# The causal mask of an attention kernel, moved from a TensorE product into VectorE's maximum

### What does this kernel compute?

```python
q = x @ Wqa @ Wqb                              # 16 heads of 128 + 64 (rotary)
ckv = x @ Wkva
compressed, k_pe = (ckv[..., :64], ckv[..., 64:])
kv = compressed @ Wkvb
scores = jnp.einsum('bhnd,bhmd->bhnm', qf, kf) * scale
causal = jnp.tril(jnp.ones((n, n), dtype=bool))
scores = jnp.where(causal, scores, jnp.finfo(scores.dtype).min)
attn = jax.nn.softmax(scores, axis=-1)
out = jnp.einsum('bhnm,bhmd->bhnd', attn, v)
...
x = x + _L0_attn_ref(_layernorm(x, axis=-1), ...)
x = x + _L0_ffn_ref(_layernorm(x, axis=-1), ...)
```

### What was edited?

The mask product and its two bf16 operands are taken out. VectorE's maximum becomes one instruction with two inputs, the scores in PSUM and a row of N = 1024 mask columns in SBUF (zero except for the last 128). It adds them, multiplies by -1, writes the result over the scores in PSUM, and puts the minimum of each row into nmax. The exponential reads the negated scores with scale -1. The mask is loaded at the start of attention instead of in the preparation, and statistics of the preparation's norm share one buffer.

```diff
-        mask = sb("mask", [P, P])
-        stats, aggr = sb("stats", [P, 2, NT, 6]), sb("aggr", [P, 2, NT, 2])
+        stats, aggr = sb("stats", [P, NT, 6]), sb("aggr", [P, 2, NT, 2])
-            sp.dma_start(mask[:], ins["mask"]).then_inc(tables_loaded, 16)
-            dve.wait_ge(tables_loaded, 48)
-            nc.vector.tensor_copy(t.ident_b[:], t.ident[:])
-            nc.vector.tensor_copy(t.mask_b[:], mask[:])
+            dve.wait_ge(tables_loaded, 32)
...
+        lrep, ones, mask = sb("lrep", [P, 4, P]), sb("ones", [P, 1]), sb("mask_row", [P, N])
...
             load_wq(0)
+            sp.dma_start(mask[:, N - P:N], ins["mask"]).then_inc(mask_loaded, 16)
...
-                                diag = e == off + w
                                 last = mm(nc, sps[:, at + s:at + e], q[:, a, tok], kt[:, s - off:e - off],
-                                          k == 0 and kk == 0, k == 1 and not diag)
-                    mm(nc, sps[:, at + off + w - P:at + off + w], t.ident_b[:], t.mask_b[:], False, True)\
-                        .then_inc(s_ready, 1)
+                                          k == 0 and kk == 0, k == 1)
+                    last.then_inc(s_ready, 1)
...
                     nc.scalar.activation(probs[c][:, c * (r % 2), a, off:off + w], sps[:, at:at + w], ACT.Exp,
-                                         bias=nmax[:, c, a, j:j + 1], scale=1.0,
+                                         bias=nmax[:, c, a, j:j + 1], scale=-1.0,
                                          accum_out=lsum[:, c, a, j:j + 1]).then_inc(e_done, 1)
...
-                    nc.vector.tensor_reduce(out=nmax[:, c, a, j:j + 1], in_=sps[:, at:at + PW[c][j]],
-                                            axis=AX.X, op=ALU.max, negate=True).then_inc(m_ready, 1)
+                    s = sps[:, at:at + PW[c][j]]
+                    nc.vector.tensor_tensor_reduce(out=s, in0=s, in1=mask[:, N - PW[c][j]:N], scale=-1.0, scalar=3.0e38,
+                                                   op0=ALU.add, op1=ALU.min, accum_out=nmax[:, c, a, j:j + 1])\
+                        .then_inc(m_ready, 1)
...
+                if r == BODIES[0]:
+                    nc.vector.memset(mask[:, 0:N - P], 0.0)
+                    dve.wait_ge(mask_loaded, 16)
```

More of the change, by code:

```diff
@@ L329, in norm_stats @@
                 for i in range(NT):
-                    nc.vector.bn_stats(stats[:, b % 2, i, :], xb[:, b % 2, i, :]).then_inc(st1, 1)
+                    nc.vector.bn_stats(stats[:, i, :], xb[:, b % 2, i, :]).then_inc(st1, 1)
                 vector_waits(nc, spot_v, st1, NT * b + NT)
                 for i in range(NT):
-                    nc.vector.bn_aggr(aggr[:, b % 2, i, :], stats[:, b % 2, i, :]).then_inc(st2, 1)
+                    nc.vector.bn_aggr(aggr[:, b % 2, i, :], stats[:, i, :]).then_inc(st2, 1)
                 dve.wait_ge(st2, NT * b + NT)
@@ L464, in attention @@
         nmax, lsum, linv = sb("nmax", [P, 2, 2, 4]), sb("lsum", [P, 2, 2, 4]), sb("linv", [P, 2, 2, 4])
-        lrep, ones = sb("lrep", [P, 4, P]), sb("ones", [P, 1])
+        lrep, ones, mask = sb("lrep", [P, 4, P]), sb("ones", [P, 1]), sb("mask_row", [P, N])
         linv_b = sb("linv_b", [P, 2, QC])
@@ L475, in attention @@
         acc_loaded = [sem("x_first_half_loaded"), sem("x_second_half_loaded")]
-        x2_stored = sem("x2_stored")
+        x2_stored, mask_loaded = sem("x2_stored"), sem("mask_loaded")
         q_ps, q_rot, q_add, q_high, q_split = (sem("q_ps"), sem("q_rotated"), sem("q_added"), sem("q_high"),
@@ L1621, in sb @@
                 return at.enter_context(nc.sbuf_tensor(name, shape, dt))
-            t.ident_b, t.mask_b = sb("ident_b", [P, P], BF16), sb("mask_b", [P, P], BF16)
             t.cosT, t.sinT = sb("cosT", [P, N]), sb("sinT", [64, N])
```

### What did one profiled run look like?

How to read it: one execution, slowest core, us unless ns; L and a number is a source line. 1 busy time by engine, 2 the same in 40 slices (tenths; PEclk the granted TensorE clock), 3 DMA queues, 4 the chain that set the end, 5 groups by cost and what they waited for, 6 DMA issues and landing times. The chain is left out here.

```text
span 1928.0 us, 33080 instructions
## 1 busy us (share of the span) xinstructions
PE 1800.3 (93%) x12036; PEld 1435.6 (74%) x12036; DVE 1151.6 (60%) x2290; ACT 981.0 (51%) x2291; POOL 581.6 (30%) x482
## 2 busy tenths in 40 slices
PE   4648999999999999999999999999599999999998
PEld 3436777777777777777777777777388888888887
DVE  4526667666766767676676767666544545454543
ACT  2426566566656656666666666665233333333332
POOL 5344334343433434343343434332011101110100
PEclk8769999999999999999999999999799999999999
DMA  8030000001200000200000100000400000000000
GB/s 230 33 147 17 9 9 10 17 10 34 75 10 9 10 18 23 77 18 9 10 9 31 39 10 18 9 1 12 137 1 23 1 22 23 22 1 23 12 12 12
DMA packets 39852, 57.53 MB, mean 30 GB/s; under 512 B 4624, under 2 KB 32592, under 8 KB 39184
## 3 DMA queue, kind: packets, MB, share of 16 engines
q1 hardware_dynamic: 39696, 55.42, 9.0%
HBM read 40.21 MB, written 15.20 MB: 29 GB/s over the span
## 5 line engine op out<-in xcount | busy, mean ns | idle before, releaser
L821 ACT ACTIVATE probs<-aps,nmax 128x256 f32<-128x256 f32 (+7 forms) x512 | 378.5, 741 | 294.4 <-DVE nmax L862 294.1
L862 DVE TENSOR_REDUCE nmax<-aps 128x1 f32<-128x256 f32 (+7 forms) x512 | 380.7, 754 | 240.0 <-PE aps L42 237.1
L761 PE MATMUL aps<-ident,probs 128*128 128x128 f32 x2304 | 322.4, 274 | 0.4 <-DVE pT L884 0.3
L42 PE MATMUL aps<-kTh,qh 128*128 128x512 f32 (+3 forms) x768 | 303.2, 395 | 7.2 <-ACT probs L821 4.7
L761 PEld LDWEIGHTS aps<-ident,probs 128*128 128x128 f32 x2304 | 256.5, 141 | 20.3 <-issue 7.3
L42 PE MATMUL aps<-pT,v 128*64 128x512 f32 (+3 forms) x1536 | 268.9, 492 | 0.8 <-DVE pT L884 0.8
L42 PE MATMUL aps<-kTl,qh 128*128 128x512 f32 (+3 forms) x768 | 257.6, 343 | 0.0
L832 ACT COPY pT<-aps 128x512 f32<-128x512 f32 (+3 forms) x448 | 209.4, 479 | 62.3 <-PE aps L761 53.4
L42 PE MATMUL aps<-kTh,ql 128*128 128x512 f32 (+3 forms) x768 | 221.8, 343 | 0.0
L926 POOL TENSOR_TENSOR rot<-rot 64x512 f32<-64x512 f32 x128 | 163.5, 1277 | 184.4 <-DVE rot L874 184.4
L42 PEld LDWEIGHTS aps<-pT,v 128*64 128x64 f32 x1536 | 101.9, 136 | 139.6 <-issue 124.9
(11 more groups left out here) (182 smaller groups left out, 3232.9 us busy)
## 6 DMA issues: line engine op xcount, KB each, us to landing
wqs<-wq_scratch SPq DMA_DIRECT2D x32, 384.0 KB, 3.0
xb<-in_x SPq DMA_DIRECT2D x4, 1024.0 KB, 8.2
acc<-in_x SPq DMA_DIRECT2D x8, 512.0 KB, 3.9
x_scratch<-acc SPq DMA_DIRECT2D x8, 512.0 KB, 2.9
x<-x_scratch SPq DMA_DIRECT2D x8, 512.0 KB, 3.9
out<-x SPq DMA_DIRECT2D x7, 512.0 KB, 3.0
wq_scratch<-wq_all SPq DMA_DIRECT2D x8, 384.0 KB, 4.9
keys_scratch<-stage SPq DMA_DIRECT2D x2, 1536.0 KB, 5.1
```

The costliest lines, as they stand in the source:

```text
L42: return nc.tensor.matmul(out, lhsT, rhs, start=start, stop=stop, skip_group_check=True)
L761: last = nc.tensor.transpose(tps[:, TS.index(x) % 3, j * P:(j + 1) * P], probs[c][:, c * (pair % 2), a, off:off + P], t.ident[:])
L821: nc.scalar.activation(probs[c][:, c * (r % 2), a, off:off + w], sps[:, at:at + w], ACT.Exp, bias=nmax[:, c, a, j:j + 1], scale=1.0, accum ...
L862: nc.vector.tensor_reduce(out=nmax[:, c, a, j:j + 1], in_=sps[:, at:at + PW[c][j]], axis=AX.X, op=ALU.max, negate=True).then_inc(m_ready, 1)
```

### What were the times without the change?

| | kernel before |
|---|---|
| profiled execution, its own time | 1929.84 us |
| its span | 1928.0 us |
| busy: TensorE / VectorE / ScalarE / GpSimd | 1800.3 / 1151.6 / 981.0 / 581.6 us |
| 150 to 700 us: TensorE / VectorE / ScalarE busy, of 550 us | 545.57 / 375.71 / 341.71 us |
| 150 to 700 us: granted clock | 1.00 |
| 1450 to 1928 us (experts): TensorE / VectorE busy, of 478 us | 452.85 / 221.34 us |
| mask products: number, median duration | 512, 230 ns |
| their weight loads: number, median duration | 512, 96 ns |

### What did the forecast say?

The prediction took TensorE to set the pace in the attention loop. Removing 512 mask products gives 51 us, waits take back 13 us, leaving a gain of 38 us: 1,893 us, range 1,874 to 1,924 us.

### Faster or slower?

Run time went down by 2.1%.

The changed kernel took 1887.78 us (median of 4 runs, 1887.14 to 1890.02) beside 1929.49 us for the kernel before: ratio 0.9786, 95% interval 0.9773 to 0.9798, or 41.7 us less.

A forecast was written before the change was run, and what follows sets the result against it.

The forecast's parts named there:

- TensorE's queue in the attention loop: Attention loop: TensorE sets the pace, busy 545.57 of 550 us; removing 512 mask products gives 51 us.
- What one mask product costs: TensorE, per score tile: 0.13 us before a product of the same kind, 0.07 us before transposes or the values product.
- VectorE's instruction: VectorE, attention loop: reading the mask and writing back should cost little beside the reduction's 691 ns for 512 columns.
- The readout of the minimum: VectorE: the maximum may need a small instruction of its own, 0.1 to 0.2 us per tile, 50 to 100 us.
- The waits: Attention loop: TensorE waits for the chain over VectorE; 0.4 us per pair, 13 us in all, taken back.
- the slack of 0.24 us: Exponential's end at 769.58 to the score tile reusing its bank at 769.82; said to shrink on both sides.
- The way to the other side: VectorE's combined instruction needs twice the reduction's time per element, over 300 us more; about 1,965 us; chance of slower 0.12.

### Why was the prediction right?

The time came from where it was forecast: TensorE's queue in the attention loop. The prediction said 1,893 us (1,874 to 1,924); the kernel took 1887.78 us, 41.7 us less than before where 37 us had been forecast. Two terms of its sum were too large, and one reading behind them failed.

- **Main cause.** TensorE's queue in the attention loop is busy all the time (600.00 of 600 us from 700 to 1300 us before the change), and 512 mask products were taken out of it, which gives 48 us. With the product gone and the old reduction kept (no mask at all) the kernel took 1885.08 us, 44.6 us less. With the product put back beside the new VectorE instruction it took 1933.08 us, so the whole gain is the product's.
- **What one mask product costs.** The prediction charged 0.13 us in front of a product of the same kind and 0.07 us in front of transposes or the product with the values. Measured were 0.117 and 0.072 us, so 48 us instead of 51 us. The part of the 0.13 us that falls on the next product is real: that product of 512 columns took 0.31 us to its successor before and takes 0.23 us after. It is paid once per switch: with a second mask product behind each first the kernel took 1957.22 us, only 0.054 us more for each.
- **VectorE's instruction.** It was expected at the speed of the reduction, and it is: 695 ns for 512 columns against 691 ns. The readout of the minimum was foreseen, with 0.1 to 0.2 us per tile and 50 to 100 us in all. This term was mis-sized. The readout's record is 142 ns but overlaps the end of the large instruction; the exponential starts only 0.07 us later, and VectorE's busy time grew by 19.1 us.
- **The waits.** The step that failed is the slack of 0.24 us read from an exponential that ended at 769.58 and a score tile that started at 769.82. The row behind that exponential is ScalarE's readout of the row sum, which ended at 769.67, and TensorE started 0.15 us later. This distance is 0.14 to 0.15 us before and after the change and in three of its variants; with the mask product issued twice TensorE came later, and it was 0.18 us. So the slack was about nothing, and the tile had to wait as soon as anything moved. It waits 0.15 us: half because TensorE arrives earlier (0.08 us in the kernel without a mask), half because VectorE's chain is longer (0.07 us with the product put back). Nearly all other places had room. So the waits cost 0.15 us per pair, 5 us, not the 0.4 us and 13 us that the prediction took back as an allowance, without a row for its size.
- **The way to the other side**, an instruction of twice the time per element and 1,965 us, did not happen: from 128 to 1024 columns its time grows by 1.02 ns per column, that of the reduction by 1.05 ns.

51 - 13 = 38 us was forecast, and 48 - 5 = 43 us was found in the attention loop (43.3 us from the first to the last score product). The two misses have opposite signs and partly cancel, so that the number came nearer than its terms. The other 1.6 us are lost outside the loop: in the profiled execution the preparation was 1.9 us longer, at a mean granted clock (between 2.4 and 1.2 GHz) of 0.70 from 60 to 110 us instead of 0.77, and what follows the loop 0.6 us shorter. That was no part of the forecast, and its cause stays open, as it does for most of the 3.4 us by which the kernel with the product put back is slower than the one before: the loop explains at most 1 us of them.

### What carries over to other kernels?

Read the cost of a small product in a full TensorE queue from starts, and include the product behind it: here a record of 0.23 us stood for a slot of 0.04 us until the next product started, and the true cost in front of a score product was 0.12 us. A product that only adds a constant to a tile that VectorE reads anyway can move into VectorE's instruction, if VectorE has room and the chain through it is not what TensorE waits for. When you read slack, take the last instruction of the releasing engine (here the readout of an accumulator) and the time until the waiting engine starts, not the end of the large instruction.

### What did the runs show of the hardware that was not expected?

- A readout of VectorE's accumulator has a record of 142 ns but lengthened the chain by only 0.07 us.
- The mask product of 128 columns costs about the same in bf16 (0.04 us of its own and 0.08 us on the next) and in fp32r, the type of the score products (0.06 and 0.05 us): 1929.41 against 1929.70 us over 512 of them.
- TensorE's waits of 0.15 us do not show as idle time. The record of the ten transposes in front of the waiting score tile grew from 1.26 to 1.30 us, and the engine counts as busy for 599.71 of 600 us. Here they were seen in the distance of starts.
